# Moving the next layer's loads, the queries' copy and a subtraction in a two-layer expert and attention kernel

### What does this kernel compute?

```python
x = x + 0.5 * moe(LN(x), Wg, w1, w2)          # top-2 routing, relu(d @ w1) @ w2 per expert
x = x + attention(LN(x))
x = x + 0.5 * moe(LN(x), Wg, w1, w2)

# attention: 16 query heads, 4 key heads, two score halves of width 16 each
energy = einsum('bqhad,bkhad->bahqk', qd, kd)
scores = softmax(where(causal, NEG, energy) / sqrt(D), axis=-1)
diff   = scores[:, 0] - lam * scores[:, 1]
diff   = softmax(where(causal, NEG, diff), axis=-1)
att    = einsum('bhqv,bvhd->bqhd', diff, v)
att    = att * rsqrt(mean(att * att) + EPS) * rms_w * (1 - LAM_INIT)
return att.reshape(b, s, E) @ Wo
```

### What was edited?

The zeros for the second layer and the weights of its first two experts are issued behind the loads of the joined rows; before, they stood among the last experts of the first layer. In attention's head, VectorE's subtraction of the unit before comes ahead of the inverse of the current unit, no longer between two row maxima. ScalarE copies the next head's queries right behind the weights, ahead of an exponential.

```diff
@@ SyncE
             def experts(l):
-                def step(e, b, more):
+                def step(e, b):
                     n = NE * l + e
-                    if more or l == 0:
-                        sp.wait_ge(s_whi, 8 * n + 4)
-                        sp.wait_ge(s_wlo, 8 * n + 4)
-                        load_up(e + 2 if more else e + 2 - NE, b)
-                    if more:
-                        sp.wait_ge(s_dT, n + 1)
-                        sp.wait_ge(s_placef, n + 1)
-                        load_dispatch(l, e + 2, b)
-                    if more or l == 0:
-                        sp.wait_ge(s_y, 3 + 3 * n + 3)
-                        load_down(e + 2 if more else e + 2 - NE, b)
+                    sp.wait_ge(s_whi, 8 * n + 4)
+                    sp.wait_ge(s_wlo, 8 * n + 4)
+                    load_up(e + 2, b)
+                    sp.wait_ge(s_dT, n + 1)
+                    sp.wait_ge(s_placef, n + 1)
+                    load_dispatch(l, e + 2, b)
+                    sp.wait_ge(s_y, 3 + 3 * n + 3)
+                    load_down(e + 2, b)
...
-                    zero_dispatch(1)
-                for b in range(2):
-                    step(NE - 2 + b, b, False)
...
+            def next_layer():
+                zero_dispatch(1)
+                for b in range(2):
+                    n = NE - 2 + b
+                    sp.wait_ge(s_whi, 8 * n + 8)
+                    sp.wait_ge(s_wlo, 8 * n + 8)
+                    load_up(b, b)
+                    sp.wait_ge(s_y, 3 + 3 * n + 3)
+                    load_down(b, b)
+
             experts(0)
             load_joined()
+            next_layer()
             set_output()
             experts(1)
@@ ScalarE, head
                         if v := unit_at(h, hh, u, -2, first, last):
                             weights(*v)
+                        if v := unit_at(h, hh, u, -2, first, last):
+                            next_queries(*v)
                         if u < 8 and (v := unit_at(h, hh, u, 2, first, last)):
                             exps(v[0], v[2], 0, v[3])
                         if v := unit_at(h, hh, u, -2, first, last):
-                            next_queries(*v)
                             if v[2] == SUM_AFTER and v[0] > 0:
                                 copy_sum(v[0] - 1)
@@ VectorE, head
                         ready = unit_at(h, hh, u, -1, first, last)
+                        if ready:
+                            dve.wait_ge(s_scaled, 8 * h + u)
+                            if not last:
+                                dve.memset(unused[:, :], 0.0)
+                            subtract(ready[0], ready[2])
                         if u < 8:
                             invert(h, u)
                             if v := unit_at(h, hh, u, 1, first, last):
                                 row_max(v[0], v[2], 1)
-                        if ready:
-                            dve.wait_ge(s_scaled, 8 * h + u)
-                            if not last:
-                                dve.memset(unused[:, :], 0.0)
-                        if ready:
-                            subtract(ready[0], ready[2])
                         if u < 8 and (v := unit_at(h, hh, u, 2, first, last)):
                             row_max(v[0], v[2], 0)
                         if ready:
                             shift(ready[0], ready[2])
```

More of the change, by code:

```diff
@@ L455, in experts @@
                     for b in range(2):
-                        step(2 * i + b, b, True)
+                        step(2 * i + b, b)
                 if l == 0:
```

### Where does the old version spend its time?

The page is one execution under the profiler, slowest core; times in us unless marked ns, Lnnn a source line. Parts: engine busy times, 40 slices in busy tenths (PEclk is TensorE's granted clock), DMA queues, the critical chain, the costliest instruction groups (busy, mean ns, idle before and its releaser), DMA issues.

```text
span 799.6 us, 14723 instructions
## 1 busy us (share of the span) xinstructions
PE 661.2 (83%) x4844; PEld 523.4 (65%) x4844; DVE 612.2 (77%) x1526; ACT 496.8 (62%) x1269; POOL 407.0 (51%) x633
## 2 busy tenths in 40 slices
PE   4879999927768888888888888888886777999994
PEld 4669999914446556555656555655654656899994
DVE  5736766525969999999999999999988683866761
ACT  2346655511478888888787878788775134566551
POOL 1543234225446677776677766677653035432342
PEclk9989999966969999999999999999999769999998
DMA  9956647990000000000000000000000013676431
GB/s 208 354 151 199 204 140 191 224 293 0 2 0 1 2 1 1 2 1 2 1 2 0 2 1 2 1 1 1 2 1 1 27 61 100 207 199 216 142 70 13
DMA packets 46321, 60.47 MB, mean 76 GB/s; under 512 B 5327, under 2 KB 40609, under 8 KB 46240
## 3 DMA queue, kind: packets, MB, share of 16 engines
q1 hardware_dynamic: 38832, 51.31, 21.1%
q0 software_dynamic: 7424, 8.34, 5.5%
HBM read 44.71 MB, written 17.12 MB: 77 GB/s over the span
## 4 chain that ended last, share of the span: by engine, by line
PE 43%; DVE 26%; issue 13%; ACT 9%; DMA 5%; POOL 3%; POOLq 0%; SPq 0%; DVEq 0%; ACTq 0%
DVE nmax L1322 13%; ACT exps_ L749 5%; PE ps L1012 5%; DVE exps_ L1342 5%; PE ps L900 4%; PE ps L902 4%; PE ps L901 4%; PE ps L915 3%; PE ps L1026 3%; PE ps L929 3%; PE ps L931 3%; PE ps L930 3%; PE ps L1061 3%; POOL dispatched L518 2%; DMA residual<-ysb,place 2%
## 5 line engine op out<-in xcount | busy, mean ns | idle before, releaser
L749 ACT ACTIVATE exps_<-ps,nmax 128x1024 f32<-128x1024 f32 (+7 forms) x256 | 189.8, 743 | 40.3 <-DVE nmax L1322 38.0
L1322 DVE TENSOR_REDUCE nmax<-ps 128x1 f32<-128x1024 f32 (+7 forms) x256 | 190.2, 743 | 25.4 <-PE ps L1013 23.9
L1012 PE MATMUL ps<-kst,qst 128*128 128x512 f32 (+3 forms) x384 | 137.7, 421 | 51.9 <-ACT exps_ L749 39.0
L595 POOL TENSOR_SCALAR exps_<-exps_,zlam,zrec 128x1024 f32<-128x1024 f32 (+7 forms) x128 | 119.9, 937 | 113.4 <-DVE zrec L1328 111.6
L1012 PEld LDWEIGHTS ps<-kst,qst 128*128 128x128 f32 x384 | 66.8, 203 | 85.3 <-ACT exps_ L749 52.8
L1334 DVE CUSTOM_DVE_ANT_0 exps_<-exps_ 128x1024 f32<-128x1024 f32 (+7 forms) x128 | 117.9, 921 | 0.0
L763 ACT ACTIVATE weightsT<-ps 128x384 f32<-128x384 f32 (+1 forms) x192 | 93.9, 490 | 34.1 <-PE ps L1026 30.3
L1026 PE MATMUL ps<-const,exps_ 128*128 128x128 f32 x576 | 101.1, 287 | 11.9 <-DVE exps_ L1342 11.8
L1061 PE MATMUL ps<-weightsT,vst 128*32 128x128 f32 x1152 | 97.0, 284 | 0.0
L1242 DVE SCALAR_TENSOR_TENSOR hlo<-ps,hhi 128x256 fp32r<-128x256 f32 x128 | 53.9, 424 | 55.7 <-ACT hhi L672 55.6
L900 PE MATMUL ps<-dhi,w1hi 128*128 128x320 f32 x256 | 80.7, 315 | 4.2 <-DVE dlo L1227 3.6
(11 more groups left out here) (154 smaller groups left out, 1426.2 us busy)
## 6 DMA issues: line engine op xcount, KB each, us to landing
w1raw<-in_L_ffn_w SPq DMA_DIRECT2D x16, 1024.0 KB, 9.1
w2raw<-in_L_ffn_w SPq DMA_DIRECT2D x16, 1024.0 KB, 6.7
dispatched<-zeros SPq DMA_DIRECT2D x2, 2709.0 KB, 20.4
dsp<-dispatched SPq DMA_DIRECT2D x14, 258.0 KB, 6.0
dsp<-dispatched SPq DMA_DIRECT2D x14, 129.0 KB, 6.1
x<-in_L_attn_x SPq DMA_DIRECT2D x2, 512.0 KB, 5.2
x<-residual SPq DMA_DIRECT2D x8, 128.0 KB, 2.4
out<-x SPq DMA_DIRECT2D x2, 512.0 KB, 2.9
```

The costliest lines, as they stand in the source:

```text
L595: pool.tensor_scalar(e1, e1, zlam[:, b:b + 1], zrec[:, b, 1:2], ALU.mult, ALU.mult).then_inc(s_scaled, 1)
L749: act.activation(ex[u % UB][s][:, 0:n], score_region(u, s)[:, 0:n], ACT.Exp, bias=nmax[:, u % UB, s:s + 1], scale=1.0, accum_out=zsum[:, u ...
L1012: pe.matmul(o[:, a:b], q, keys, start=True, stop=(b < n))
L1322: dve.tensor_reduce(nmax[:, u % UB, s:s + 1], score_region(u, s)[:, 0:n], AX_X, ALU.max, negate=True).then_inc(s_nm, 1)
```

### How long did it take before?

| what | value |
|---|---|
| median of 3 runs (lowest, highest) | 797.5 us (793.85, 799.31) |
| the profiled execution, its span | 801.39 us, 799.6 us |
| busy share of TensorE, VectorE, ScalarE, GpSimd | 83%, 77%, 62%, 51% |
| VectorE in the 20 slices of 20 us from 220 us on | nine tenths or more, in the last two eight and six |
| VectorE row maxima (L1322), 256 | 190.2 us, mean 743 ns |
| VectorE subtractions (L1334), 128 | 117.9 us, mean 921 ns |
| VectorE shifts (L1342), 128 | 75.0 us, mean 586 ns |
| GpSimd scalings (L595), 128 | 119.9 us, mean 937 ns |
| indirect scatters into residual (first layer), into out (second) | 7.2 us and 5.1 us to landing, medians of 24 each |
| zeros for one layer; weights of one expert | 2,709 KB; 1,024 KB twice |

### Did it help?

The edit hardly moved the run time (-0.34%).

The changed kernel took 793.63 us, median of 20 runs, against 796.36 us before: a ratio of 0.9966, 95% interval 0.9955 to 0.9978. That is 2.7 us faster, about a third of the 7.5 us that the prediction counted from 797.5 us.

The account below looks back on a forecast made before the run. The prediction took accumulating scatters to bound the first expert layer's end and VectorE to bound attention. From 797.5 us it took 3 us for transfers and 5 for the queries' copy: 789.5, forecast as 790 us, range 778 to 802.

Parts of the forecast that it names:

- The transfers: End of the first expert layer: moving zeros and weights away saves about 1, 1.2 and 0.6 us, some 3 us.
- The copy: Attention's head ends: queries copied ahead of a 0.71 us exponential let the next scores start up to 0.7 us sooner, some 5 us.
- The waits that the prediction had read: Attention: TensorE waits in 13 places, 12.1 us, for the copied queries.
- The subtraction: Attention: moving it ahead of the inverse only turns the order of the cycle; counted as nothing.
- VectorE the bound: Attention: VectorE's slices stand at nine tenths, so only its waits are left to win.
- scalings that come late: Attention: wide scalings miss the earlier subtraction, VectorE waits 0.1 us more in 128 units, about 810 us; slower by over 1% 0.11.
- The 383 us: Attention: VectorE's row maxima, subtractions and shifts take 383 us of about 400.

### Why was the prediction wrong?

The prediction forecast 790 us: 3 us from the moved transfers, 5 us from the queries copied sooner, nothing for the subtraction. The kernel gained 2.7 us. **The main cause: the subtraction's move takes away what the sooner copy wins.** In ratios to the kernel before, transfers as before, and in brackets the length of most heads in which TensorE's granted clock was 1.00:

| | subtraction between the maxima | subtraction ahead of the inverse |
|---|---|---|
| queries behind the exponential | 1 (23.59 us) | 1.0015, 0.9991 to 1.0039 (23.48 us) |
| queries ahead of it | 0.9942, 0.9917 to 0.9968 (23.23 us) | 1.0030, 1.0012 to 1.0048 (23.54 us) |

The copy alone saves 4.6 us; with the subtraction moved too, the pair costs 2.4 us. So beside the sooner copy the subtraction's move costs some 7 us. With only the transfers moved the kernel took 791.72 us against 794.96, 4.2 us less (ratio 0.9947). Transfers and pair together make 0.9947 x 1.0030 = 0.9977, and 0.9966 was measured.

- **The transfers (predicted 3 us): right in mechanism, and in size within the error.** The measured 4.2 us has an interval of 2.6 to 5.8. With 4 MB of weights and 2.7 MB of zeros out of the way, the last scatter landed in 3.11 us; the prediction took 5.1, the median of the second layer. Its other steps held: the last expert's own rows, not the scatter ahead, now release its scatters, and the loads issued later cost attention nothing that the trace shows. The median landing of the five scatters issued between 150 and 172 us fell from 7.8 to 3.7 us, with the 16 DMA engines over nine tenths busy for nearly all of that stretch before. The Trainium skill, DMA: Bandwidth & Descriptors, in its section on queues, rings and completion order, says that each DMA engine takes turns between queues by whole packets; the landings agree with a scatter that waits its turn behind bulk transfers, though no run here shows single packets.
- **The copy (predicted 5 us): right alone, lost in company.** The step that failed is taking the copy for the only thing that the next head's scores wait for, and adding its gain to a subtraction's move that was put at nothing. The scores also need the bank that the exponential behind the copy frees: with the copy alone moved, the 9.6 us for which TensorE's matmuls waited for queries (280 to 580 us) vanished and their waits for exponentials grew from 28.8 to 39.7 us. The waits that the prediction had read, those of the weight loads, went only from 11.3 to 10.0 us there. Copying first paid where ScalarE would have waited for that exponential's maximum, 0.14 us in the head's end that was looked at; there the scores came 0.16 us sooner after the weights, and the whole head took 0.36 us less (23.59 to 23.23 us, 16 heads, 5.8 us). Moving the subtraction out from between the maxima brings that maximum early, so ScalarE has no such wait: with it, a head took 23.48 us without the sooner copy and 23.54 us with it.
- **The subtraction (predicted nothing): its size was right alone, its reasons were not.** The prediction called VectorE the bound, at nine tenths busy (true of the 17 slices from 240 to 580 us, not from 220 on), and feared scalings that come late. Scalings came in time: VectorE waited for one once, 0.7 us at the very end. The 383 us that it added up are durations that overlap at their ends, more than the loop's own 382.1 us in that trace; VectorE was busy for 22.42 us of a head's 23.59. What it didn't see is that subtraction and scaling hold each other up when they run side by side. Apart, the 256 columns' subtraction took 419 instead of 1,004 ns and the scaling 554 instead of 1,387 (first two rows before, then with both attention moves; 240 to 595 us):

```profile
L1334 DVE CUSTOM_DVE_ANT_0 exps_<-exps_ 128x256 f32<-128x256 f32 x15 | 15.1, 1004 | 0.0
L595 POOL TENSOR_SCALAR exps_<-exps_,zlam,zrec 128x256 f32<-128x256 f32 x15 | 20.8, 1387 | 1.6
...
L1335 DVE CUSTOM_DVE_ANT_0 exps_<-exps_ 128x256 f32<-128x256 f32 x15 | 6.3, 419 | 0.0
L595 POOL TENSOR_SCALAR exps_<-exps_,zlam,zrec 128x256 f32<-128x256 f32 x16 | 8.9, 554 | 4.0 <-DVE zrec L1329 2.6
```

Not every form gained: the 896 columns' subtraction, now beside other work of GpSimd, rose from 1,119 to 1,251 ns. In all the subtractions fell by 17.8 us. The Trainium skill, SBUF — State Buffer, in its section on who interferes with whom, says that a VectorE instruction with two inputs from SBUF and a GpSimd instruction that reads SBUF exclude each other; the trace agrees, with these means.

- **And why 18 us less of VectorE bought no time.** The two maxima of a unit pair now stand back to back, and the second wants scores that TensorE can only make once an exponential has freed the bank. With both attention moves, transfers as before, VectorE's waits for scores rose from 17.1 to 22.9 us and TensorE's for exponentials from 28.8 to 55.0 us (280 to 580 us). That VectorE's busy time alone doesn't set the loop in this order is shown by taking 39 us of it away: with half of every subtraction left out as well, the kernel took 787.02 us, only some 13 us less, and a head 22.79 instead of 23.54 us.

Waits in 280 to 580 us (total us, times, longest us), two rows before and two with both attention moves:

```profile
DVE nmax L1322 <- PE ps L1013: 17.1, 14, 1.8
PE ps L1012 <- ACT exps_ L749: 28.8, 33, 1.2
...
DVE nmax L1323 <- PE ps L1014: 22.9, 50, 1.3
PE ps L1013 <- ACT exps_ L749: 55.0, 51, 1.4
```

TensorE's part in that round shows a second time, in heads in which its granted clock stood at 0.50 (1.2 GHz) for some 3 us, so that the head's mean was 0.93:

| | head at a clock of 1.00 | VectorE idle in it | head at a mean clock of 0.93 |
|---|---|---|---|
| before | 23.59 us | 1.17 us | 24.17 us |
| with both attention moves | 23.54 us | 1.96 us | 24.80 us |

Such a head costs 0.58 us more in the old order and 1.26 us more in the new one; in the changed kernel's trace two of them took 24.78 and 24.86 us. That the old order covers part of TensorE's slow stretch with VectorE's work is the likely reading; no run tests it.

Left open: with both attention moves and the transfers as before the kernel ran 2.4 us slower in the timed runs, though at the full clock its head is 0.05 us shorter. The dearer heads at a lower clock pull that way; whether they make up the 2.4 us isn't shown. Nor is it shown how 0.16 us at a head's end becomes 0.36 us a head, or tried how much a shorter subtraction would bring in the old order.

### What carries over to other kernels?

Two changes that fill the same gap don't add: before adding their gains, name the wait that each one shortens and ask whether the other has already closed it; then time them in a two-by-two. An engine at nine tenths of its time can still be held by a round through others; leave out a piece of its work and see how much of it reaches the time. Bulk loads that nobody needs soon belong behind the small transfers that the next stage waits for.

### What did the hardware show unexpectedly?

- VectorE's shift has one input, and yet collides: with both attention moves and the shift put between the two row maxima (801.92 us), it ran beside GpSimd's scaling, and 128 columns took 1,048 ns instead of 379. The Trainium skill, SBUF — State Buffer, in its section on who interferes with whom, lists tensor_scalar among the operations whose two-port modes can hold the pair shared with GpSimd; this run agrees.
- A GpSimd instruction can show a long time for little work: 256 columns of scaling took 1.46 us beside an 896-column subtraction of 1.11 us in the kernel before.
- One execution can mislead: the spans differed by 7.9 us, the medians by 2.7. The same attention code took 382.1 us from first row maximum to last shift in the profile of before and 379.5 us with only the transfers moved; the granted clock between 380 and 500 us was 0.96 in the one and 0.99 in the other. Most heads at a clock of 1.00 took 23.6 us in both.
